# What follows a batch spread over the next batch's chunks, two buffers for rows to scatter, and resident cross keys, in a decoder layer

### What does this kernel compute?

```python
def _L0_attn_ref(x, wq, wk, wv, wo):
    q, k, v = (x @ wq), (x @ wk), (x @ wv)        # in heads of 8; rope on q and k; k, v shared by 4 heads
    scores = where(causal, q k^T / sqrt(8), -inf)
    return softmax(scores) @ v @ wo
def _L0_xattn_ref(query, key, values, mask, W_out):
    energy = where(mask == 0, -1e20, q k^T)       # 512 x 77 per head
    return softmax(energy / sqrt(128)) @ v @ W_out.T
def _L0_ffn_ref(x, gate_w, Wg, Wu, Wd, Sg, Su, Sd):
    top_v, top_i = top_k(x @ gate_w, 2)
    top_p = softmax(top_v)
    expert_out = sum over the two experts e of top_p * ((silu(x Wg_e) * (x Wu_e)) @ Wd_e)
    return expert_out + (silu(x @ Sg) * (x @ Su)) @ Sd
x = layernorm(x + _L0_attn_ref(x, ...))
x = layernorm(x + _L0_xattn_ref(x, ctx, ctx, mask, W_out))
x = layernorm(x + _L0_ffn_ref(x, ...))
```

### Which lines change?

The tail of a batch is cut into steps and these are placed between chunks of the next batch's slots. The residual add, the statistics and their aggregation stand behind chunks of slot 0 of the next iteration; for cross-attention the projection stands at its first chunk, normalisation and transpose in slot 1, router logits and the choice of experts in slot 2, rank and placement in slot 3. GpSimd computes the inverse deviation at the head of slot 0, and there, behind it, scatters the rows of the batch before the last one; the rows have two buffers, by the parity of the batch (`rows_of`). The cross keys of all batches and the mask row are loaded once, in iteration 3, into `K_cross`, which GpSimd sets to zero beforehand; a cross unit loads only its queries. The loops over iterations 6 and 7 are unrolled. In the last iteration the shared expert's parts stand behind other slots. The diff, cut (left out are a buffer's declaration, lines removed that stand again unchanged in a step, further places of `rows_of` for `is_last`, and the unrolling on the other engines):

```diff
-        more = B * 2 * 16 - B * 3 * 16
-        return self.turn(3 * 16) + more if self.cross else self.turn(2 * 16)
+        return self.turn(16) + B * 16 if self.cross else self.turn(2 * 16)
+
+    def cross_keys(self, g):
+
+        return (self.k * G + g) * B * SK + (self.it + self.off // BODY - B) * SK
 
...
 
-def is_last(n):
-
-    return int(isinstance(n, int) and n == B)
+def rows_of(n):
+
+    return (n + 1) % 2
...
                 k = u.k
                 sp.dma_start(Q[0:ROWS, k, :, :].rearrange("p g t -> p (g t)"),
                              q_rows[batch, k].unsqueeze(1).to_broadcast([HD * PARTS, PARTS, G * S])).then_inc(qk_in[k], 16)
-                if u.cross:
-                    sp.dma_start(K[0:ROWS, k, 0:G * SK].rearrange("p (g k) -> p g k", g=G),
-                                 c_rows[k].rearrange("d r p g (b k) -> (d r p) g b k", b=B)[:, :, batch - B, :]).then_inc(qk_in[k], 16)
-                    sp.dma_start(K[MASK_ROW:MASK_ROW + MASK_ROWS, k, 0:G * SK], c_mask[:, batch - B, :]).then_inc(qk_in[k], 16)
-                else:
+                if not u.cross:
...
-                        if k == 3:
-                            sp.dma_start(c_mask[0].rearrange("b (g k) -> g b k", g=G), mask_bias[0:G, :].rearrange(
-                                "g (b k) -> g b k", b=B)).then_inc(c_stored, 16)
-                            sp.dma_start(c_mask[1:MASK_ROWS].rearrange("r b n -> (r b) n").unsqueeze(0), const_rows[0:1, 0:1, 0:G * SK].to_broadcast(
-                                [1, (MASK_ROWS - 1) * B, G * SK])).then_inc(c_stored, 16)
+                    if isinstance(it, int) and it == 3:
+                        if k == 0:
+                            sp.wait_ge(c_stored, PARTS * PARTS * 16)
+                            sp.wait_ge(k_cross_zeroed, 1)
+                            sp.dma_start(K_cross[MASK_ROW:MASK_ROW + 1, 0:KV * G * B * SK].rearrange("p (a n) -> p a n", a=KV * G),
+                                         mask_bias[0:1, :].unsqueeze(1).to_broadcast([1, KV * G, B * SK])).then_inc(k_cross_in, 16)
+                        n = G * B * SK
+                        sp.dma_start(K_cross[0:ROWS, k * n:(k + 1) * n],
+                                     c_rows[k].rearrange("d r p g n -> (d r p) (g n)")).then_inc(k_cross_in, 16)
...
-            sp.wait_ge(c_stored, (PARTS * PARTS + 2) * 16)
...
+                    if u.cross:
+                        pe.wait_ge(k_cross_in, (KV + 1) * 16)
...
-                                                K[:, u.k, g * SK:(g + 1) * SK], start=True, stop=True)
+                                                K_cross[:, u.cross_keys(g):u.cross_keys(g) + SK], start=True, stop=True)
...
-                    nc.tensor.matmul(bank[:, :], K[:, u.k, c * SK:c * SK + P],
+                    nc.tensor.matmul(bank[:, :], K_cross[:, u.cross_keys(c):u.cross_keys(c) + P],
...
-                    wait(pe, pair_s, (n - (B + 1)) * PAIR_STEPS)
+                    wait(pe, pair_s, (n - (B + 1)) * PAIR_STEPS - (PAIR_STEPS - 1))
...
-                    if c == 1 and k == 3 and tail.exists:
+                    if c == 0 and k == 3 and last_tail.exists and last_tail.cross:
+                        rank_pairs(last_tail.n)
+                    if c == (2 if tail.cross else 1) and k == 3 and tail.exists:
                         attn_transpose(tail.n, tail.cross)
                     if c == (steps - 1 if old.cross else mid) and old.exists:
                         out_transpose(old)
-                    if c == mid + 1 and k == 3 and tail.exists:
-                        project(tail.n, tail.cross)
-                    if c == steps - 1 and k == 0 and last_tail.exists:
-                        x_transpose(last_tail.n, last_tail.cross)
+                    if c == mid + 1 and k == 3 and tail.exists and not tail.cross:
+                        project(tail.n, False)
+                    if c == steps - 1 and k == 0 and last_tail.exists and not last_tail.cross:
+                        x_transpose(last_tail.n, False)
+                    if last_tail.exists and last_tail.cross:
+                        if (k, c) == (0, 0):
+                            project(last_tail.n, True)
+                        if (k, c) == (1, 2):
+                            x_transpose(last_tail.n, True)
                     if c == 3 and isinstance(it, int) and it == 0 and 1 <= k < B - 1:
                         pe.wait_ge(rot_used, k + 2)
                         project_q(k + 1)
-                    if c == mid and k == 1 and last_tail.exists and last_tail.cross:
+                    if c == 1 and k == 2 and last_tail.exists and last_tail.cross:
...
-            with pe.Fori(B + 2, 2 * B) as it:
-                for k in range(BODY):
-                    slot(it, k, True, True)
+            for it in range(B + 2, 2 * B):
+                for k in range(BODY):
...
             for k in range(BODY):
                 slot(2 * B, k)
+            slot(2 * B + 1, 0)
             shared_hidden(0)
-            slot(2 * B + 1, 0)
             slot(2 * B + 1, 1)
             shared_down(0)
             slot(2 * B + 1, 2)
             shared_hidden(1)
+            slot(2 * B + 1, 3)
             for b in range(1, B):
                 if b + 1 < B:
...
-                    if c == 2 and k == 3 and tail.exists:
+                    if c == (3 if tail.cross else 2) and k == 3 and tail.exists:
                         act.wait_ge(aT_ready, tail.n)
                         nc.scalar.copy(attnT[:, :], tb[:, :]).then_inc(aT_out, 1)
-                    if c == steps - 1 and k == 0 and last_tail.exists:
+                    if c == steps - 1 and k == 0 and last_tail.exists and not last_tail.cross:
                         act.wait_ge(xT_ready, n)
-                        if last_tail.cross:
+                        act.wait_ge(x_stored, n * X_STORE)
+                        nc.scalar.copy(xparts[:, 0, :], tb[:, :]).then_inc(xhi, 1)
+                    if last_tail.exists and last_tail.cross:
+                        if (k, c) == (1, 3):
+                            act.wait_ge(xT_ready, n)
                             act.wait_ge(x2_split, n - B)
                             nc.scalar.copy(xnT[:, :], tb[:, :]).then_inc(xnT_s, 1)
-                        else:
-                            act.wait_ge(x_stored, n * X_STORE)
-                            nc.scalar.copy(xparts[:, 0, :], tb[:, :]).then_inc(xhi, 1)
-                    if c == 1 and k == 2 and last_tail.exists and last_tail.cross:
+                        if (k, c) == (2, 0):
+                            act.wait_ge(xnT_s, n - B)
+                            nc.scalar.copy(x2h[:, n - (B + 1), :], xnT[:, :]).then_inc(xhi, 1)
+                        if (k, c) == (2, 1):
+                            act.wait_ge(ln_done, n)
+                            nc.scalar.copy(x_all[:, last_tail.batch, :], x_new[:, :, :].rearrange("p i d -> p (i d)")).then_inc(x_kept, 1)
+                        if (k, c) == (2, 2):
+                            wait(act, rows_free, n - B - 1)
+                            nc.scalar.copy(x_rows[:, rows_of(n - B), :, 0, 0:D], x_new[:, :, :]).then_inc(row_hi, 1)
+                    if c == 1 and k == 3 and last_tail.exists and last_tail.cross:
                         act.wait_ge(gap_s, n - B)
                         nc.scalar.activation(gap_e[:, :], gap[:, :], ACT.Exp).then_inc(gape_s, 1)
 
                         act.wait_ge(row_lo, n - B)
-                        of = x_rows[:, is_last(n - B), :, :, 0:2 * D]
+                        of = x_rows[:, rows_of(n - B), :, :, 0:2 * D]
                         nc.scalar.copy(of[:, :, 1, :], of[:, :, 0, :]).then_inc(rows_ready, 1)
...
                     wait_apart(act, ln_done, n, passed)
                     nc.scalar.copy(x_all[:, last_tail.batch, :], x_new[:, :, :].rearrange("p i d -> p (i d)")).then_inc(x_kept, 1)
-                    if last_tail.cross:
-                        act.wait_ge(xnT_s, n - B)
-                        nc.scalar.copy(x2h[:, n - (B + 1), :], xnT[:, :]).then_inc(xhi, 1)
-                        if not is_last(n - B):
-                            act.wait_ge(rows_free, n - B)
-                        nc.scalar.copy(x_rows[:, is_last(n - B), :, 0, 0:D], x_new[:, :, :]).then_inc(row_hi, 1)
 
                 if isinstance(it, int) and it == 1:
...
 
             for k in range(BODY):
                 slot(2 * B, k)
+            slot(2 * B + 1, 0)
             shared_silu(0)
-            for k in range(BODY - 1):
+            for k in range(1, BODY):
                 slot(2 * B + 1, k)
             for b in range(1, B):
...
-            def residual(n, batch):
...
+            def residual(n, batch, step):
+
+                if step == 0:
+                    dve.wait_ge(y_ready, n)
+                    nc.vector.tensor_tensor(z[:, :, :].rearrange("p i d -> p (i d)"), tb[:, :], x_all[:, batch, :],
```

(149 more changed lines are left out.)

31 lines of the change are left out of this document (5 added, 26 removed).

### Where does the old version spend its time?

One profiled execution on the slowest core, in us unless ns is written; L12 is line 12 of the kernel. 1 busy time (PEld: TensorE's weight loads), 2 busy tenths in 40 slices (PEclk: granted clock), 3 DMA queues, 4 the chain that ended last, 5 costly groups with the idle time before them and its releaser, 6 DMA issues.

```text
span 484.8 us, 10157 instructions
## 1 busy us (share of the span) xinstructions
PE 386.4 (80%) x2939; PEld 222.5 (46%) x2940; DVE 282.2 (58%) x810; ACT 253.6 (52%) x510; POOL 184.8 (38%) x297
## 2 busy tenths in 40 slices
PE   3577999995999899978899886846787999999600
PEld 1423344452445344533445443424446877887500
DVE  5477568989677767752476763824663433433152
ACT  1102556875476466657586864735521656655414
POOL 3523334646132313253121254251660344444434
PEclk9857779999699889988999997979779999999955
DMA  5471025430122102013663231100112222221152
GB/s 190 151 209 64 22 65 157 139 96 32 49 75 66 31 30 64 29 31 73 181 142 108 58 91 39 39 33 2 34 44 52 67 62 60 60 64 43 35 174 87
DMA packets 35297, 36.93 MB, mean 76 GB/s; under 512 B 9497, under 2 KB 29137, under 8 KB 35137
## 3 DMA queue, kind: packets, MB, share of 16 engines
q1 hardware_dynamic: 25404, 24.19, 17.1%
q10 hardware_dynamic: 7589, 7.65, 5.7%
q0 software_dynamic: 2272, 4.69, 2.9%
HBM read 24.58 MB, written 11.78 MB: 75 GB/s over the span
## 4 chain that ended last, share of the span: by engine, by line
PE 54%; DVE 18%; issue 9%; POOL 6%; ACT 6%; DMA 4%; SPq 1%; ACTq 0%; POOLq 0%; DVEq 0%
PE ov L599 8%; PE sc L543 7%; DVE neg_max L1250 5%; PE st L579 5%; PE mT L781 5%; PE sc L766 4%; PE st L766 4%; POOL x_sorted L1505 2%; PE sc L546 2%; ACT probs L884 2%; PE oT L609 2%; DMA K<-c_mask 2%; PE tb L628 2%; DVE x_new L1131 2%; PE ov L592 1%
## 5 line engine op out<-in xcount | busy, mean ns | idle before, releaser
L1250 DVE TENSOR_REDUCE neg_max<-sc 128x1 f32<-128x384 f32 (+4 forms) x240 | 136.6, 596 | 64.5 <-PE sc L546 43.0
L884 ACT ACTIVATE probs<-st 128x512 f32<-128x512 f32 (+1 forms) x176 | 94.1, 560 | 73.8 <-PE st L579 71.5
L543 PE MATMUL sc<-K,Q 72*128 72x128 bf16 (+3 forms) x256 | 71.3, 332 | 20.1 <-DVE neg_max L1250 11.9
L1461 POOL TENSOR_SCALAR_AFFINE_SELECT probs<-probs 128x512 f32<-128x512 f32 x64 | 40.5, 636 | 102.9 <-ACT probs L884 101.6
L579 PE MATMUL st<-Q,K 75*128 75x512 bf16 (+3 forms) x256 | 67.9, 318 | 5.2 <-ACT probs L884 4.0
L1570 POOL DMA_INDIRECT y_pairs<-probs,t_at x39 | 37.3, 958 | 57.5 <-ACT probs L997 56.2
L543 PEld LDWEIGHTS sc<-K,Q 72*128 72x128 bf16 x256 | 21.7, 101 | 65.7 <-DVE neg_max L1250 44.8
L599 PE MATMUL ov<-probs,v_unit 128*32 128x128 f32 (+3 forms) x512 | 48.5, 475 | 1.4 <-POOL probs L1461 1.4
L546 PE MATMUL sc<-causal,ident_bf 128*128 128x128 bf16 (+2 forms) x176 | 46.6, 265 | 0.0
L879 ACT ACTIVATE probs<-st 77x512 f32<-77x512 f32 x64 | 37.0, 593 | 18.3 <-PE st L574 17.8
L1505 POOL DMA_INDIRECT x_sorted<-early,pair_row x32 | 31.6, 987 | 31.2 <-issue 18.1
(11 more groups left out here) (239 smaller groups left out, 699.7 us busy)
## 6 DMA issues: line engine op xcount, KB each, us to landing
Q<-q_rows SPq DMA_DIRECT2D x32, 288.0 KB
early<-x_sorted SPq DMA_DIRECT2D x39, 65.0 KB, 1.8
probs<-y_pairs SPq DMA_DIRECT2D x8, 256.0 KB, 5.2
q_rows<-xparts SPq DMA_DIRECT2D x12, 128.0 KB, 2.2
early<-in_w_gate ACTq DMA_DIRECT2D x2, 748.0 KB, 5.5
early<-in_w_up ACTq DMA_DIRECT2D x2, 748.0 KB, 4.3
k_rows<-parts SPq DMA_DIRECT2D x3, 384.0 KB, 2.9
K<-k_rows SPq DMA_DIRECT2D x16, 72.0 KB
```

The costliest lines, as they stand in the source:

```text
L543: nc.tensor.matmul(bank[:, n * w:(n + 1) * w], Q[0:ROWS, u.k, g, i * P:(i + 1) * P], K[0:ROWS, u.k, 0:w], start=(n == 0), stop=False, skip ...
L884: nc.scalar.activation(probs[:, u.off % 2, a:a + w], bank[:, 0:w], ACT.Exp, scale=float(HD) ** -0.5).then_inc(p_ready, 1)
L1250: nc.vector.tensor_reduce(to, of, AX_X, ALU.max, negate=True).then_inc(s_used, 1)
L1461: pool.affine_select(out=diag, in_=diag, compare_op=ALU.is_ge, fill=0.0, base=0, pattern=[[0, G], [1, P]], channel_multiplier=-1).then_inc ...
```

### How fast was the old version?

| | us |
|---|---|
| median of 3 runs | 488.46 (488.0 to 489.29) |
| the profiled execution | 486.62 |
| its span | 484.8 |
| TensorE (PE) busy | 386.4 (80%) |
| VectorE (DVE) busy | 282.2 (58%) |
| ScalarE (ACT) busy | 253.6 (52%) |
| GpSimd (POOL) busy | 184.8 (38%) |
| share of the last-ending chain | PE 54%, DVE 18%, issue 9%, POOL 6%, ACT 6%, DMA 4% |

### What was expected?

The prediction took TensorE, the fullest engine, to set the pace. Scatters -5 and -3, keys -3, tails -3.5 and costs +1 summed to -13.5 us of 488.46, giving 475 us, range 466 to 485.

### What happened to the run time?

New time over old: 0.970, so faster.

The changed kernel takes 471.75 us (median of 4 runs, 470.56 to 476.54) against 488.85 us (488.0 to 489.29) of the kernel before: a ratio of 0.970, interval 0.966 to 0.975. By the medians that is 17.1 us less, by the ratio 14.5 (12 to 17). Where the executions of a kernel fall into two groups over 1.5% apart, the slower at a lower granted clock, its ratio is that of the faster group. The profiled execution is the slowest of the four (476.54 us, span 474.8). In a second set of runs the same kernel took 468.41 us against 486.48, ratio 0.969 (0.962 to 0.975), and was profiled at a span of 465.6 us.

The account below looks back on a forecast made before the run.

Parts of the forecast that it names:

- Scatters, predicted 8 us: Cross-attention tails: inverse deviation placed ahead of GpSimd's scatters saves about 5 us at 285 to 310 us, 3 in the drain.
- Keys, predicted 3 us: Cross-attention loads: two of three loads go, the queries stay, saving 3 of 8.4 us of waits.
- Tails, predicted 3.5 us, 0.5 for each of seven: Tails no longer hold VectorE in one piece; with TensorE nearly full in self-attention, 0.5 us each, 3.5 us saved.
- Costs, predicted 1 us: GpSimd's memset of resident keys and the last batch's later ranking behind more shared-expert work add 1 us.
- The strongest way to the slower side: Last iteration: GpSimd's sixteen scatters (21 us) delay expert tiles more than the cross stage gains, about 491 us; slower 0.07.

### Why was the prediction right in its sum, and which of its terms were not?

The prediction said 475 us, faster, from a sum of -13.5 us. The changed kernel takes 471.75 us against 488.85 before, 17.1 us less by the medians and 14.5 us by the ratio of 0.970. That the sum came out this near is in part luck: the gain of the tails and the costs were both put too low, and the two misses have opposite signs.

**The main cause of the gain is that tails no longer stand in one piece in the way of the next batch,** in two forms. (1) Eight indirect DMAs of GpSimd, 10.6 us from the first to what stands behind them, stood ahead of the inverse deviation that the next LayerNorm waits for. With only this moved (with the second buffer and two iterations unrolled), the kernel before took 0.977 (0.967 to 0.986) of the time, 11 us less; in its trace the units 25 to 32 took 44.3 us and not 50.1, and the first expert tile began 7.4 us sooner, counted from the 25th unit. (2) The residual, statistics and normalisation held VectorE while TensorE's scores waited for row maxima. With only the four self-attention tails put back in one piece, the changed kernel lost 8 us (ratio 0.987 instead of 0.970), in which TensorE's clock has a part; the trace shows 3.7 us for three of the four tails at an equal share of half clock.

**Scatters, predicted 8 us: held.** The prediction took it that the stretch with the eight scatters would become as full as the one ahead of it (5 us), and that 3 us would go in the drain. With the scatters alone moved the trace gave 7.4 us, 5.8 in the iterations with scatters and 1.6 from the last unit to the first tile, and the time 7 to 16 us; a part of it is TensorE's clock (17 us of half clock from the 25th unit to the first tile, and 27 before). With the whole change TensorE was busy 18.16 of 23 us there, so the stretch did not get as full as the 22.55 of 25 ahead of it. Put ahead of the inverse deviation in the changed kernel, a swap of two lines, the scatters made it 1.9% slower than before the change (1.019).

**Keys, predicted 3 us: about the size, not the reason.** The prediction took 3 us off the 8.4 us in which the chain waited for mask rows. Those waits stayed, 5.86 and 3.59 us, now for the queries alone. With the keys loaded for each unit again the trace is 3.0 us longer between the 14th and the 32nd unit, of which up to 1.5 us can be the clock; there SyncE issues two more transfers (0.8 and 0.5 us) for each unit. In time the difference of 4 us is within the intervals.

**Tails, predicted 3.5 us, 0.5 for each of seven: mis-sized.** This is the term that failed. It read TensorE's busy 44.76 us of 48 in self-attention as "nearly full", so that little could be won there. But an average over a whole batch hides a hole of 1.2 to 1.5 us behind each self tail; the reading should have gone to the slot behind the tail. Three self tails alone are 3.7 to 4.5 us in the traces, all four 8 us in time, and of the 10.7 us that the whole change gave from the 25th to the 32nd unit, 4.9 are left when the scatters' 5.8 are taken off. But these are not a net gain. From the 20th unit to the first expert tile the kernel before takes 113.7 us, the one with only the scatters moved 105.9, and the changed kernel 108.9 and 107.4 in its two profiles. What is gained beyond the scatters behind the 25th unit is lost again ahead of it and in the drain. The spread of the cross tails was not run alone.

**Costs, predicted 1 us: mis-sized, and in the wrong place.** The prediction named a memset and the later ranking of the last batch. The expert tiles start no later behind the last residual (30.1 us, 31.2 before). Most of what came back is in the drain, the last iterations in which few units are left: there an iteration is too short to hide eight scatters, GpSimd's split of the rows stands behind them, ScalarE's copy of the rows waits for the split, and the copy that the last projection needs stands behind it in ScalarE's order. The way from the last unit to the last residual grew from 4.7 to 9.1 us. With that one copy moved behind the other it was 5.4 us, and the first expert tile began 5.1 us sooner, counted from the last unit. So the 3 us that the prediction gave the scatters for the drain were taken back by the same scatters, one engine further on: from the last unit to the first expert tile the changed kernel takes 39.2 us, the kernel before 35.9.

**The strongest way to the slower side** was sixteen scatters (21 us) that delay the expert tiles, about 491 us. It did not come. The third batch's scatters did move into the last iteration, but in the kernel before they stood at the very end of the one ahead of it, already behind the last inverse deviation, and ran later (from 342.23 us, now from 332.96). The last batch's ended sooner too (the last began at 352.1 us, 363.6 before). The kernel with the scatters ahead of the inverse deviation did come to 493.15 us, but not this way: there GpSimd was idle for 15.0 us ahead of the last eight scatters, which waited for rows that a late LayerNorm had delayed; they began at 355.6 us and the first tile at 371.8.

What stays open: 2 us between the 5th and the 14th unit that neither the tails nor another experiment accounts for, the 1.1 us or more that the 20th to the 25th unit takes longer after the change, the net worth of the cross tails' spread, and the part of the unrolled loops, which was not tried alone.

### What carries over to other kernels?

Read what a spread tail is worth from the slot behind it, not from the engine's average over the batch: 93% busy still hid 1.2 to 1.5 us behind every self tail. Take a gain up to the next point that all work has to pass, since the 10.7 us between two units here were 7.5 us at the first expert tile. When slow work of an in-order engine is moved off one chain, follow it through the shortest iteration (the drain), and look what stands behind its result in the program order of the next engine. Long issues like indirect DMAs belong behind whatever short work of that engine somebody waits for.

### What did the runs show of the hardware?

**The clock of TensorE is part of what a hole costs, and of the spread between runs.** In the kernel with the self tails in one piece TensorE was busy 3.97 us of 7, and the clock fell in the next stretch; the changed kernel in its first profile was busy 6.14 of 7, and it fell too. These are that kernel's and then the changed kernel's windows (the clock is the last but two):

```profile
206.00:213.00 7.00, 3.97 (x40) 1.87 (x36) 4.51 (x18) 4.30 (x10) 4.76 (x11) 1.00 0.14 43
213.00:220.00 7.00, 6.54 (x53) 2.71 (x46) 1.43 (x4) 3.38 (x6) 1.64 (x5) 0.58 0.40 106
```

```profile
200.00:207.00 7.00, 6.14 (x63) 2.82 (x60) 5.36 (x19) 5.44 (x12) 5.14 (x12) 1.00 0.13 46
207.00:214.00 7.00, 6.25 (x33) 2.26 (x33) 2.81 (x10) 3.33 (x7) 2.54 (x6) 0.52 0.13 22
```

In its second profile the same program, equally busy before it, kept the clock:

```profile
197.00:204.00 7.00, 6.15 (x63) 2.82 (x60) 5.36 (x19) 5.44 (x12) 5.12 (x12) 1.00 0.14 46
204.00:211.00 7.00, 6.03 (x68) 2.78 (x68) 4.04 (x12) 4.87 (x11) 2.50 (x6) 1.00 0.33 79
```

0.5 is the lower of the two levels, 1.2 GHz, and 1.0 the upper, 2.4 GHz. From the 14th to the 15th unit the first profile took 12.5 us, the second 9.9: 2.6 us for one fall, in a program that did not change. The Trainium skill, page "TensorE: Matmul & The Clock Gate", section "Part 1: The HAM clock gate (the "warmup" mystery)", has the throttled clock as the default, which activity releases. The fall behind 3.97 of 7 us agrees with that; the pair at 6.14 and 6.15 shows that the same work was followed by the lower clock in one execution and by the upper in another. So differences of 2 to 3 us in one such stretch say nothing of a change unless the clock is compared with them.

**VectorE stood still for 2.9 us in an instruction of 0.2 us.** In the changed kernel (timeline):

```profile
298.36 2.94 DVE L1177 TENSOR_TENSOR member<-chosen 128x32 bf16<-128x32 f32 x1
...
298.99 1.15 POOL L1504 TENSOR_TENSOR x2l<-xnT,x2h 128x512 bf16<-128x512 f32 x1
300.10 1.14 POOL L1513 TENSOR_TENSOR early<-x_new,early 128x512 bf16<-128x512 f32 x1
```

Elsewhere this instruction takes 0.19 to 0.25 us, and in the kernel before it does so in all four batches. It ends as the second of GpSimd's two subtractions ends. A copy of 128x4 elements took 2.60 us (0.17 elsewhere) beside the same pair at 323.01 us. Both stand in the second profile of the changed kernel too (2.92 and 2.59 us), and where the scatters were put ahead of the inverse deviation, so that the pair did not run beside this instruction, it took 0.19 us. The Trainium skill, page "SBUF — State Buffer", section "SBUF: two separate sides", calls the port pair that VectorE and GpSimd share an exclusive lock, which the other engine has to wait for in full. The trace agrees in that VectorE waited to the very end, and here it was for two GpSimd operations in a row, with no turn for VectorE between them. Its record begins 0.63 us before the first of the two, while GpSimd is busy with the last scatter. In the fourth slot of a cross iteration the ranking waits for just that instruction.
